# Four staging places for the expert weights, own places for transposed rows, and the last block folded into the expert block

**Profile.** One profiled execution on the slowest core, in us unless ns is written; L12 is line 12 of the kernel. 1 busy time (PEld: TensorE's weight loads), 2 busy tenths in 40 slices (PEclk: granted clock), 3 DMA queues, 4 the chain that ended last, 5 costly groups with the idle time before them and its releaser, 6 DMA issues. The chain is left out here.

```text
span 590.1 us, 15623 instructions
## 1 busy us (share of the span) xinstructions
PE 430.8 (73%) x4814; PEld 356.3 (60%) x4814; DVE 422.8 (72%) x1100; ACT 318.5 (54%) x571; POOL 329.2 (56%) x322
## 2 busy tenths in 40 slices
PE   5787507447438576569089999999999999992770
PEld 1277506446415254337069999899999999992450
DVE  3679987477795486474458888888888888882377
ACT  3474446665343785543156666766666676670110
POOL 5532211777774777766016667667667668876000
PEclk9797856668568799789689999999999999997695
DMA  8940201221212534478335444554343443110797
GB/s 220 276 111 1 82 10 41 87 90 53 83 54 68 160 110 142 133 167 118 85 64 96 95 86 99 97 93 88 82 85 80 84 88 66 47 37 0 280 360 215
DMA packets 115709, 62.44 MB, mean 106 GB/s; under 512 B 67635, under 2 KB 108817, under 8 KB 114608
## 3 DMA queue, kind: packets, MB, share of 16 engines
q1 hardware_dynamic: 106736, 44.51, 31.6%
q0 software_dynamic: 8896, 16.94, 9.8%
HBM read 24.54 MB, written 24.28 MB: 83 GB/s over the span
## 5 line engine op out<-in xcount | busy, mean ns | idle before, releaser
L1416 POOL DMA_INDIRECT expert_out<-dens,ct x150 | 169.4, 1129 | 95.3 <-issue 64.1
L537 POOL DMA_INDIRECT sorted_rows<-rows,slot x128 | 129.0, 1008 | 69.6 <-issue 47.8
L1359 ACT ACTIVATE xn<-p_nd,vcol 128x256 f32<-128x256 f32 x150 | 69.7, 465 | 55.0 <-PE p_nd L1307 55.0
L1398 DVE SCALAR_TENSOR_TENSOR ex<-p_ga,vup,xn 128x256 f32<-128x256 f32 x150 | 72.1, 481 | 21.5 <-ACT xn L1359 14.0
L1323 PE MATMUL p_cy<-region,rows 128*128 x450 | 86.0, 220 | 0.0
L1324 PE MATMUL p_cy<-region,rows 128*128 x450 | 85.7, 219 | 0.0
L1322 PE MATMUL p_cy<-region,rows 128*128 x450 | 84.2, 220 | 1.9 <-DVE dens L1377 1.9
L1387 DVE SCALAR_TENSOR_TENSOR rows<-ex,rows 128x768 f16<-128x768 f32 x75 | 71.8, 958 | 18.5 <-ACT rows L1349 15.5
L1349 ACT ACTIVATE rows<-ex 128x768 f16<-128x768 f32 x75 | 63.2, 843 | 5.1 <-DVE ex L1398 1.5
L1159 PE MATMUL p_xT<-identh,rows 128*128 128x128 f16 x128 | 14.4, 281 | 62.3 <-DVE rows L872 57.4
L1159 PEld LDWEIGHTS p_xT<-identh,rows 128*128 128x128 f16 x128 | 11.2, 128 | 68.0 <-DVE rows L872 60.5
(11 more groups left out here) (257 smaller groups left out, 1273.7 us busy)
## 6 DMA issues: line engine op xcount, KB each, us to landing
region<-expert_out SPq DMA_DIRECT2D x8, 1024.0 KB, 12.9
wst<-in_L_ffn_We_dram SPq DMA_DIRECT2D x12, 384.0 KB, 3.9
ct<-in_ctx_dram SPq DMA_DIRECT2D x8, 512.0 KB, 6.1
acc<-in_x_dram SPq DMA_DIRECT2D x8, 512.0 KB, 7.4
rows<-rows SPq DMA_DIRECT2D x8, 512.0 KB
out_dram<-acc SPq DMA_DIRECT2D x8, 512.0 KB, 3.2
expert_out<-dens,ct POOLq DMA_INDIRECT x150
wst<-in_L_ffn_We_dram SPq DMA_DIRECT2D x12, 192.0 KB, 4.5
```

The costliest lines, as they stand in the source:

```text
L537: pool.indirect_dma_start(out=sorted_d, out_offset=bass.IndirectOffsetOnAxis(ap=slot[:, k, j, m:m + 1], axis=0), in_=rows[:, k, j, m, :], ...
L1359: nc.scalar.activation(tgl[:, k, :], p_tg[k][:, 0:S], ACT.Gelu, scale=DOWN, bias=vcol[:, bass.ds(e * (2 * KR) + KR + k, 1)]).then_inc(tgl_ ...
L1398: nc.vector.scalar_tensor_tensor(thid[:, c % R, k, :], p_ta[k][:, 0:S], vup[:, bass.ds(e * (2 * KR) + k, 1)], tgl[:, k, :], ALU.add, ALU.m ...
L1416: pool.indirect_dma_start(out=y_d, out_offset=bass.IndirectOffsetOnAxis(ap=tmeta[:, c, h, 1:2].bitcast(U32), axis=0), in_=tyo[:, c % R, h, ...
```

**Starting point.**

- time, median of 3 runs: 591.91 us (590.33 to 592.28)
- the profiled execution: 591.86 us, its span 590.1 us
- busy, share of the span: TensorE / VectorE / ScalarE / GpSimd: 73% / 72% / 54% / 56%
- first expert tile: load issued / last GpSimd scatter issued: 293.2 us / 542.3 us
- shared branch of groups 6 and 7: first matmul / last add of it: 549.45 us / 572.1 us
- one addition of expert outputs on VectorE, 128x1024, float32: 1.2 us
- loads of expert outputs, `region<-expert_out`: x8, 1024.0 KB each
- stores of the result, `out_dram<-acc`: x8, 512.0 KB each

**Computes.**

```python
def _L0_ffn_ref(x, Ws1, bs1, Ws2, bs2, We1, be1, We2, be2, Wr, br):
    D, E, HS, HR, TAU = 128, 12, 256, 384, 1.5
    def _geglu(h):
        a, g = jnp.split(h, 2, axis=-1)
        return a * jax.nn.gelu(g, approximate=False)
    xf = x.reshape(-1, D)
    ys = _geglu(xf @ Ws1 + bs1) @ Ws2 + bs2
    logits = (xf @ Wr + br) / TAU
    top_val, top_idx = jax.lax.top_k(logits, 2)
    top_w = jax.nn.softmax(top_val, axis=-1)
    w = jnp.einsum('nke,nk->ne', jax.nn.one_hot(top_idx, E), top_w)
    act = _geglu(jnp.einsum('nd,edh->enh', xf, We1) + be1[:, None, :])
    yE = jnp.einsum('enh,ehd->end', act, We2) + be2[:, None, :]
    return (ys + jnp.einsum('end,ne->nd', yE, w)).reshape(B, T, Dm)

x = x + _L0_xattn_ref(_layernorm(x), ctx_1024, ctx_1024, w, u)   # x: 128 x 64 x 128, float32
x = x + _L0_ffn_ref(_layernorm(x), ...)
```

**Change tried.**

- `region` behind the converted weights gives two more staging places; a load waits for the conversion four experts back rather than two back, and each of the groups 4 to 7 now has three experts rather than two, so that none is left for the end of the block. ScalarE converts two of them ahead of `weigh` and one after the next group's `high`; VectorE converts two at the group's end and one after the next group's `low`.
- Groups 0 to 5 get places of their own for transposed rows (two in `ct`, one each in `dens` and `rcp`); groups 6 and 7 use the places of groups 0 and 1. `high` of the next group moves ahead in ScalarE's order.
- The third block is gone: its work stands behind the tiles in the second block, in each engine's order. SyncE waits for all scatters itself, then loads. GpSimd adds the expert outputs of groups 1 and 4; VectorE those of 0 and 2 between the passes of group 7 and the rest behind.

Left out below: a rename of `down` to `downs`, and lines of context.

```diff
--- before.py
+++ after.py
@@ -138,6 +138,8 @@
         ek = region[:, C * T_LEN:].rearrange("p (v t c) -> p v t c", v=2, t=TH)
         wexp = region[:, 0:E * KW].bitcast(F16).rearrange("p (l n) -> p l n", l=2)
+        stage = [wst[:, 0, :], wst[:, 1, :], region[:, E * KW:(E + 1) * KW], region[:, (E + 1) * KW:(E + 2) * KW]]
+        assert (E + 2) * KW <= 2 * TH * C + C * T_LEN
         MC = 512 // T_LEN
@@ -156,8 +158,10 @@
         tgl = xn[:, :, :].rearrange("p j c -> p (j c)")[:, 0:KR * S].rearrange("p (k n) -> p k n", k=KR)
         tyo = dens[:, :, :].rearrange("p s n -> p (s n)")[:, 0:R * S].rearrange("p (s h c) -> p s h c", s=R, h=2)
-        xTs = [xT[:, 0], xT[:, 1]] + [ctw[:, n * 2 * H:(n + 1) * 2 * H].bitcast(F16).rearrange(
-            "p (h l n) -> p h l n", h=2, l=2) for n in range(2)]
+        places = [xT[:, 0], xT[:, 1]] + [a[:, n:n + 2 * H].bitcast(F16).rearrange("p (h l n) -> p h l n", h=2, l=2) for a, n in (
+            (ctw, 0), (ctw, 2 * H), (dens[:, :, :].rearrange("p s n -> p (s n)"), 0),
+            (rcp[:, :, :].rearrange("p s n -> p (s n)"), 0))]
+        xTs = places + places[0:2]
         roww = rows[:, :, :, :, :].rearrange("p a j m r -> p (a j m r)")
@@ -214,7 +218,7 @@
         parts_out = sem("parts_out")
         parts_in = sem("parts_in")
-        w_ld = [sem(f"w_ld{k}") for k in range(2)]
+        w_ld = [sem(f"w_ld{k}") for k in range(4)]
         pad_out = sem("pad_out")
@@ -262,8 +266,8 @@
         ty_done = sem("ty_done")
         y_in = [sem(f"y_in{g}") for g in range(NG)]
-        add1 = sem("add1")
-        sum_done = sem("sum_done")
+        add1 = [sem("add1_v"), sem("add1_p")]
+        sum_done = [sem("sum_v"), sem("sum_p")]
         out_done = sem("out_done")
@@ -276,7 +280,7 @@
         def experts(g):
 
-            return tuple(range(2 * (g - HALF), 2 * (g - HALF) + 2))
+            return tuple(range(3 * (g - HALF), 3 * (g - HALF) + 3))
 
@@ -316,7 +320,7 @@
         def up(bank, off, g, h, f):
             cols = slice(off + f * P, off + (f + 1) * P)
-            xh, xl = xTs[g % 4][:, h, 0, :], xTs[g % 4][:, h, 1, :]
+            xh, xl = xTs[g][:, h, 0, :], xTs[g][:, h, 1, :]
             nc.tensor.matmul(bank, s1h[:, cols], xh, start=True, stop=False)
@@ -357,6 +361,24 @@
                 upg(pe, n, h, f)
                 upa(pe, n, h, f)
+
+        ASIDE = (1, 4)
+
+        def share(g):
+
+            who = int(g in ASIDE)
+            return who, len([k for k in range(g + 1) if int(k in ASIDE) == who])
+
+        def total(eng, g):
+            who, count = share(g)
+            at = acc[:, g * J:(g + 1) * J, :]
+            y = ybuf[:, g, :].rearrange("p (j k c) -> p j k c", j=J, k=2)
+            eng.wait_ge(y_in[g], 16)
+            if g in LATE:
+                eng.wait_ge(acc_done, 2 * g + 2)
+            eng.tensor_tensor(at, at, y[:, :, 0, :], ALU.add).then_inc(add1[who], 1)
+            eng.wait_ge(add1[who], count)
+            eng.tensor_tensor(at, at, y[:, :, 1, :], ALU.add).then_inc(sum_done[who], 1)
 
@@ -407,11 +429,13 @@
                 def weights(e):
 
-                    if e >= 2:
-                        sp.wait_ge(wlo_done, e - 1)
-                    sp.dma_start(wst[:, e % 2, 0:2 * HR], We1[e, :, :]).then_inc(w_ld[e % 2], 16)
-                    sp.dma_start(wst[:, e % 2, 2 * HR:KW].rearrange("p (k d) -> p k d", k=KR),
-                                 We2[e, :, :].rearrange("(k p) d -> p k d", p=P)).then_inc(w_ld[e % 2], 16)
+                    if e in (2, 3):
+                        sp.wait_ge(sum_nd, 2 * HB)
+                    elif e >= 4:
+                        sp.wait_ge(wlo_done, e - 3)
+                    sp.dma_start(stage[e % 4][:, 0:2 * HR], We1[e, :, :]).then_inc(w_ld[e % 4], 16)
+                    sp.dma_start(stage[e % 4][:, 2 * HR:KW].rearrange("p (k d) -> p k d", k=KR),
+                                 We2[e, :, :].rearrange("(k p) d -> p k d", p=P)).then_inc(w_ld[e % 4], 16)
 
@@ -422,12 +446,14 @@
                 weights(1)
                 for g in range(NG):
-                    if g > HALF:
+                    if g == HALF:
+                        weights(2)
+                        weights(3)
+                    elif g > HALF:
                         for e in experts(g):
-                            weights(e)
+                            if e + 1 < E:
+                                weights(e + 1)
                     second(g)
-                for e in experts(NG):
-                    weights(e)
 
@@ -436,8 +462,6 @@
                     sp.dma_start(sorted_d[bass.ds(ends[e], S), :].rearrange("(h p) r -> p h r", p=P),
                                  pad[:, :, :]).then_inc(padded, 16)
-                for e in experts(NG + 1):
-                    weights(e)
                 sp.wait_ge(pad_out, 16)
@@ -626,12 +650,12 @@
                     act.wait_ge(xTp_done, 2 * g + h + 1)
 
-                    if g >= 4:
-                        act.wait_ge(upa_done, 4 * (g - 4) + 2 * h + 2)
-                        act.wait_ge(lgp_done, g - 3)
-                    elif g >= 2:
+                    if g >= 6:
+                        act.wait_ge(upa_done, 4 * (g - 6) + 2 * h + 2)
+                        act.wait_ge(lgp_done, g - 5)
+                    elif g in (2, 3):
                         act.wait_ge(ekvd_done, 2 + HALF)
-                    nc.scalar.activation(xTs[g % 4][:, h, :, :], p_xT[:, :, :], ACT.Copy).then_inc(xT_done, 1)
+                    nc.scalar.activation(xTs[g][:, h, :, :], p_xT[:, :, :], ACT.Copy).then_inc(xT_done, 1)
 
@@ -644,11 +668,11 @@
 
                     for e in es:
-                        act.wait_ge(w_ld[e % 2], 32 * (e // 2 + 1))
+                        act.wait_ge(w_ld[e % 4], 32 * (e // 4 + 1))
 
                         if e == 0:
                             act.wait_ge(sum_nd, 2 * HB)
-                        nc.scalar.activation(wexp[:, 0, e * KW:(e + 1) * KW], wst[:, e % 2, :], ACT.Copy,
+                        nc.scalar.activation(wexp[:, 0, e * KW:(e + 1) * KW], stage[e % 4], ACT.Copy,
                                              scale=UP).then_inc(whi_done, 1)
@@ -708,9 +732,9 @@
                 guess(4)
                 normed(4)
+                high(4)
                 for g in range(HALF, NG):
                     this, *more = ffns(g)
-                    high(g)
                     nc.scalar.preload_act_table_set("gelu_and_others")
@@ -718,21 +742,20 @@
                     outx(g, 1)
                     gelu(act, this, 1, 1)
+                    weights(experts(g)[:2])
                     nc.scalar.preload_act_table_set("natural_log_exp_and_others")
                     weigh(g)
                     if g == HALF:
                         guess(5)
                     if g + 1 < NG:
                         normed(g + 1)
-                    weights(experts(g))
-                    if len(more) > 0:
-                        nc.scalar.preload_act_table_set("gelu_and_others")
-                    for n in more:
-                        for h in range(2):
-                            for f in range(KS):
-                                gelu(act, n, h, f)
-                weights(experts(NG))
-                weights(experts(NG + 1))
+                        high(g + 1)
+                    weights(experts(g)[2:])
+                nc.scalar.preload_act_table_set("gelu_and_others")
+                for n in more:
+                    for h in range(2):
+                        for f in range(KS):
+                            gelu(act, n, h, f)
 
@@ -945,7 +968,7 @@
                     for e in es:
                         dve.wait_ge(whi_done, e + 1)
-                        nc.vector.scalar_tensor_tensor(wexp[:, 1, e * KW:(e + 1) * KW], wst[:, e % 2, :], UP,
+                        nc.vector.scalar_tensor_tensor(wexp[:, 1, e * KW:(e + 1) * KW], stage[e % 4], UP,
                                                        wexp[:, 0, e * KW:(e + 1) * KW],
@@ -1084,6 +1107,8 @@
                     this, *more = ffns(g)
                     low(g)
+                    if g > HALF:
+                        weights(experts(g - 1)[2:])
                     for h in range(2):
@@ -1096,19 +1121,17 @@
                         scaling(5, J, TH, TH, 1.0)
                     addffn(dve, this, 1)
-                    weights(experts(g))
-                    if g == NG - 1:
-                        table()
-                    for n in more:
-                        for h in range(2):
-                            for f in range(KS):
-                                geglu(dve, n, h, f)
-                        if n == ffns(NG - 1)[-1]:
-                            spread()
-                        for h in range(2):
-                            addffn(dve, n, h)
-                weights(experts(NG))
-                weights(experts(NG + 1))
+                    weights(experts(g)[:2])
+                table()
+                weights(experts(NG - 1)[2:])
```

(105 more changed lines are left out.)

**Predicted.** The prediction took the end to be set by a chain shortened in two stretches: routing block's close to first tile, and last scatter to end. Gains 8.7 + 11.6, less 0.9, make 19.4 us: 572.5 us, range 566 to 580.

**Outcome.** New time over old: 0.9687, so faster.

The changed kernel takes 573.11 us, median of 4 runs (571.25 to 574.67), against 591.84 us for the kernel before (590.33 to 592.28): ratio 0.9687, 95% interval 0.9653 to 0.9721. It is faster by 18.7 us. The profiled executions have spans of 571.0 and 590.1 us, 19.1 us apart.

The account below looks back on a forecast made before the run.

Parts of the forecast that it names:

- Routing block: Before the first expert tile: the close waits for late conversions of experts 10 and 11; VectorE ends near 283.5, gain 8.7 us.
- GpSimd's scatters do not set the block's end: At the routing block's close: GpSimd's last scatter is issued by 277.6 us, so it does not set the close.
- Start of the tail: After the last scatter: without the block's end, loads of expert outputs start at 546.5 us rather than 549.25.
- Length of the tail: First output load to end: 8.39 MB in, 4.19 MB out at 426 GB/s, 29.5 us plus about 2.5; end at 578.5.
- 0.9 us held back for trailing stores: At the kernel's end: 0.9 us taken off the summed gain of 20.3 us for stores that trail the loads.
- Late branch: Late feed-forward passes, 22 us on TensorE and VectorE before, start near 537.6 under the last scatters and end near 560.
- GpSimd's additions: In the tail: GpSimd's four additions of 2.6 us and VectorE's twelve of 1.2 us fit inside the transfers.
- Extra conversions inside the groups: In groups 5 to 7: the added conversions fall into slack that the scatter queue leaves.
- Sum: Whole kernel: gains of 8.7 and 11.6 us make 20.3, less 0.9, so 19.4 us faster.

**Why the prediction was right, with steps that missed and offset each other.**

Forecast was 572.5 us (566 to 580); measured was 573.11. The direction, the two places where the gain arises and the sum hold.

The 19 us have two causes of about equal size. Before, the routing block stayed open for 10.1 us behind its last branch add, for four weight conversions and the waits for their loads; with these gone from its end, the first expert tile starts 10.4 us earlier. And the tail, from the last scatter to the end, is 9.4 us shorter: its loads wait for no block end (4.4 us), and VectorE no longer has the shared branch of groups 6 and 7 to compute while the expert outputs arrive (5.0 us). The tiles between took 0.7 us more. Point by point:

**Routing block.** The reading was that its end waited for the conversions of the last two experts, their loads being held up by too few staging places; forecast 8.7 us. Measured: the first tile's load moved from 293.19 to 282.80 us, 10.4 us. Right, a little undersized, by a misreading of the change: the forecast left one conversion of VectorE's behind the branch, for an end at 283.5 us. In the changed kernel every conversion stands ahead of the branch passes, the last at 260.3 us, and the last branch add ended at 281.1. In four other traces of kernels with this same routing block the first tile's load is issued at 279.5 to 281.8 us, so 10.4 us, from one trace of each kernel, is uncertain by some 3 us.

The statement that GpSimd's scatters do not set the block's end failed: VectorE was through at 281.1 us, SyncE, which waits for the scatters to land, at 281.4, and GpSimd, in its drain, at 281.8. The race is close: GpSimd was last by 0.5 to 1.4 us in four of the five traces with this block, VectorE in the fifth.

The cause there is the four conversions left behind the branch, 5.3 us, together with 4.8 us in which VectorE stood idle because their loads came late. Either part of the change cures most of it: with two staging places but three experts a group the kernel took 573.2 us, with four places but two experts a group 574.1 us, against 573.1 for both. By the trace of the kernel with places alone, four conversions behind the branch still held its block for 4.1 us longer than GpSimd did; its time was only 1.0 us longer, with overlapping intervals. So the order is enough by itself, the places take away at least the wait for the loads, and how much they leave is not settled closer than 1 to 4 us.

**Start of the tail.** It was taken, from no measured row, that without the block's end the loads would start 4.2 us behind the last scatter's issue rather than 6.9. They started 2.54 us behind it: 1.6 us better. The gap was a drain of GpSimd, 5283 ns, at the block's end, which stands behind its waits for the scatters; with the old third block put back it was there again (gap 6.93 us, and 580.5 us in all).

**Length of the tail.** This term was missed the other way. The forecast moved 12.58 MB at 426 GB/s and had 32.0 us from the first load to the end; measured were 35.87 us. The rate was read from a stretch of loads and used for the stores, which move less though the DMA engines are just as full: 311 to 344 GB/s from 555 to 568 us. An estimate from that: 4.19 MB at about 340 are 12.3 us instead of 9.8, 2.5 of the 3.9 us missed. The rest is start, landing and the last stores, in which the share falls (0.66 over the last 3 us); 0.9 us held back for trailing stores was too little. That stores are slower as stores is not shown. They go in rows of 512 bytes, the loads of expert outputs in pieces of 8 KB, and the loads of the inputs, in rows of 512 bytes as well, moved 290 GB/s at a share of 1.20 (10 to 15 us of the kernel before). So the small rows are the likelier reason; no run changed them. That the transfers and not the additions bound the tail was right and is shown: without half of the additions it lasted 35.89 us, with all of them on VectorE 36.09, and in a kernel whose loads started 12.4 us later, 35.84. In the kernel before it was 40.85 us, with the DMA share at 0.72 late in it, because VectorE still had the late branch to do when the outputs arrived, and its additions then ran back to back to 586.5 us.

For the DMA ports of the on-chip memory the Trainium skill (SBUF — State Buffer, "SBUF: two separate sides") gives a peak of about 436 GB/s. The 423 to 426 GB/s of the loads of expert outputs agree; the stores at 311 to 344 stayed a fifth to over a quarter below it.

**Late branch.** It was said that the branch of groups 6 and 7 would start behind the last tile, under the last scatters. It did (from 528.0 us, its last add at 551.4, the second half of it under the loads), but that is worth something only since the loads do not wait for it. Moved alone, with the loads in a block of their own, it made the kernel 5.8 us slower than leaving all in the third block (586.3 against 580.5 us): that block could close only with the branch's last add, 15.7 us behind the last scatter.

**GpSimd's additions.** The forecast had them fit inside the tail without harm, and they do, but they bring nothing: with all additions on VectorE the kernel took 571.3 us, not distinguishable. The engines took turns: VectorE's addition of 1.22 us stretched to 3.25, GpSimd's of 2.35 to 3.2 to 3.3. That is what the Trainium skill (SBUF — State Buffer, "Who interferes with whom") says of them: a VectorE instruction with two inputs in that memory and a GpSimd instruction that reads it hold a common port in turn. The trace agrees, with ends in turn at 545.86, 546.95, 549.14 and 550.23 us.

**Extra conversions inside the groups.** They were said to fall into slack. GpSimd's last row scatter was issued at 277.95 us rather than 276.67, 1.3 us later, and the block still closed 10.4 us earlier. In the traces of four other kernels with the same routing block it was issued at 275.2, 275.4, 276.1 and 277.7; so this cost is not clear of the spread between executions.

**Sum.** Forecast -19.4 us; the spans differ by 19.1, the medians by 18.7. Routing gave 1.7 more than forecast, the start of the tail 1.6 more, the tiles 0.7 less, the length of the tail 3.9 less, of which 0.9 was held back. Misses of 3.3 us one way and 3.7 us the other cancelled: that the sum came within 1 us is luck.

What the own places for the rows of groups 0 to 5 contribute was not run by itself.

**What to carry to other kernels.**

Ask of each wait at a block's end which engine is through last, its drain included, and what comes next when that one is cured: here the 10 us of conversions and load waits hid GpSimd's scatters, so that the second of two cures of the same wait added little or nothing. Work moved ahead of a block's end pays only if what follows does not wait for that end. Where a tail is bound by transfers, take each rate from rows of transfers that go the same way and in pieces of the same size, and do not spend a second engine on its arithmetic.

**What the hardware showed that was not expected.**

- GpSimd's drain at the expert block's end took 5283 ns in four kernels, to the nanosecond, though GpSimd had already waited for the scatters; in the kernel before, the other engines' took 0.13 to 0.87 us there. It does not need the scatters right ahead of it: in the changed kernel GpSimd's additions stand between, and the drain ended at 561.0 us, again 5.3 us behind the last of them. At the routing block's end it ended 2.0 to 2.9 us behind the last scatter's issue. Why it takes that long stays open.
- Stores of 512 KB in rows of 512 bytes moved 311 to 344 GB/s at a DMA share of 1.06 to 1.15, loads of 512 KB in rows of 512 bytes 290 at 1.20, and loads of 1 MB in pieces of 8 KB 423 to 426 at 1.01.
